# A state-space mixer: two of a batch's 32 products by C move from GpSimd to VectorE

**Profiler page.** How to read it: one execution, slowest core, us unless ns; L and a number is a source line. 1 busy time by engine, 2 the same in 40 slices (tenths; PEclk the granted TensorE clock), 3 DMA queues, 4 the chain that set the end, 5 groups by cost and what they waited for, 6 DMA issues and landing times. The chain is left out here.

```text
span 1359.1 us, 23653 instructions
## 1 busy us (share of the span) xinstructions
PE 844.0 (62%) x6997; PEld 668.5 (49%) x7044; DVE 927.9 (68%) x1460; ACT 827.7 (61%) x1601; POOL 997.9 (73%) x763
## 2 busy tenths in 40 slices
PE   4377787876877777778776512279999986800000
PEld 2165666656666566666665410137777774600000
DVE  2388998988989889899898747983333331245554
ACT  3678888897898878988866220377777773500000
POOL 2187999999899999999999720017777774367776
PEclk7689999998999999999989955559999997955555
DMA  8412405217043061250520059006767779844444
GB/s 276 64 63 2 126 1 84 71 28 127 1 29 125 10 108 38 29 125 1 68 87 28 0 175 335 0 16 194 205 203 203 205 188 122 139 150 128 131 131 120
DMA packets 156937, 140.56 MB, mean 103 GB/s; under 512 B 78057, under 2 KB 132778, under 8 KB 156594
## 3 DMA queue, kind: packets, MB, share of 16 engines
q1 hardware_dynamic: 141490, 97.46, 28.0%
q0 software_dynamic: 15360, 41.96, 14.2%
HBM read 103.28 MB, written 36.09 MB: 103 GB/s over the span
## 5 line engine op out<-in xcount | busy, mean ns | idle before, releaser
L907 DVE TENSOR_TENSOR_SCAN state<-decay,psum 128x512 f32<-128x512 f32 x512 | 580.1, 1200 | 43.0 <-PE psum L723 42.9
L373 POOL TENSOR_TENSOR state<-state,c_all 128x1024 f32<-128x1024 f32 x256 | 541.5, 2140 | 41.5 <-DVE state L907 27.1
L529 ACT ACTIVATE decay<-delta,a_neg 128x512 f32<-128x512 bf16 x512 | 337.5, 714 | 66.8 <-DVE state L907 60.5
L1283 POOL DMA_INDIRECT xg<-h_scratch,token_i x192 | 188.9, 984 | 183.7 <-POOLq L1034 110.8
L723 PE MATMUL psum<-ident_f,state 128*128 128x128 f32 x2048 | 284.3, 285 | 26.3 <-ACT y_tok L537 16.0
L711 PE MATMUL psum<-b_diag,duT 128*128 128x128 bf16 x2048 | 167.6, 228 | 151.1 <-DVE state L907 140.8
L723 PEld LDWEIGHTS psum<-ident_f,state 128*128 128x128 f32 x2048 | 234.4, 148 | 30.4 <-ACT y_tok L537 17.2
L711 PEld LDWEIGHTS psum<-b_diag,duT 128*128 128x128 bf16 x2048 | 127.9, 102 | 203.6 <-DVE state L907 179.3
L1299 DVE COPY w_buf<-weights_sb 128x512 f32 x192 | 85.1, 452 | 191.6 <-PE psum L1348 178.3
L1388 POOL DMA_INDIRECT y_gathered<-y_scratch,slot_i x128 | 121.7, 951 | 59.1 <-issue 38.4
L1341 PE MATMUL psum<-xT,w_buf 128*128 128x128 f32 x768 | 124.1, 286 | 17.0 <-ACT xT L1310 16.8
(11 more groups left out here) (160 smaller groups left out, 1034.1 us busy)
## 6 DMA issues: line engine op xcount, KB each, us to landing
y_scratch<-yb SPq DMA_DIRECT2D x192, 128.0 KB
b_diag<-diag_scratch SPq DMA_DIRECT2D x64, 256.0 KB, 5.4
c_all<-c_scratch SPq DMA_DIRECT2D x32, 512.0 KB, 5.0
weights_sb<-in_keys SPq DMA_DIRECT2D x4, 2048.0 KB, 18.1
weights_sb<-in_values SPq DMA_DIRECT2D x4, 2048.0 KB, 18.0
h_scratch<-h SPq DMA_DIRECT2D x8, 512.0 KB, 3.3
out_dram<-res SPq DMA_DIRECT2D x32, 128.0 KB, 1.7
x_all<-in_x SPq DMA_DIRECT2D x1, 3584.0 KB, 15.5
```

The source lines that it names most:

```text
L373: pool.tensor_tensor(st, st, c_all[:, 2 * g:2 * g + 2, :], ALU.mult).then_inc(pool_done, 1)
L529: ins = act.activation(decay[:, j % DA_RING, i, :], delta[:, c, :], ACT.Exp, scale=a_neg[:, c, n:n + 1])
L907: ins = dve.tensor_tensor_scan(state[:, j % H_RING, i, :], decay[:, j % DA_RING, i, :], scan_in[:, j % 2, i:2 * SEQ:2], 0.0, ALU.mult, ALU ...
L1283: pool.indirect_dma_start(xg[:, j % U, :], None, h2_dram, bass.IndirectOffsetOnAxis(ap=token_i[:, j:j + 1], axis=0)).then_inc(gathered[j % ...
```

**Timings so far.**

| what | value |
|---|---|
| time, median of 3 runs (lowest to highest) | 1362.06 us (1358.64 to 1366.4) |
| profiled execution: its own time, its span | 1360.9 us, 1359.1 us |
| busy over the span: GpSimd, VectorE, TensorE, ScalarE | 73%, 68%, 62%, 61% |
| 330 to 460 us (mixer): busy of 130.00 us, GpSimd, VectorE, ScalarE, TensorE | 121.41, 115.85, 108.05, 98.24 us |
| 460 to 590 us (mixer), the same | 125.18, 117.27, 112.08, 99.32 us |
| scans (L907), 512 of them, over the whole span | 580.1 us, 1200 ns each |
| products by C (L373), 256 of them | 541.5 us, 2140 ns each |

**Computes.**

```python
def step(h, inp):
    dt_t, u_t, B_t, C_t = inp
    dA = jnp.exp(dt_t[:, :, None] * A[None])
    dBu = (dt_t * u_t)[:, :, None] * B_t[:, None, :]
    h = dA * h + dBu
    y_t = jnp.sum(h * C_t[:, None, :], axis=-1)
    return (h, y_t)
...
y = y + x_conv * D_skip
y = y * _silu(z)
out = y @ out_proj_w.T
```

**Patch.** Behind its scans of steps 9 and 21, VectorE itself multiplies the pair by C, once it has seen its own scan done, and signals dve_done. GpSimd leaves these two steps out. TensorE's sums of the two steps wait for dve_done, and the counts of pool_done are made for 30 products a batch. The new semaphore is also entered in the list of names (left out here).

```diff
@@ -44,6 +44,8 @@
 ACT_LEAD = 3
 PE_LEAD = 2
 SUM_LAG = 2
+DVE_GROUPS = (9, 21)
+POOL_GROUPS = NG * CB - len(DVE_GROUPS)
 DT_CAP = 20.0
 
 
@@ -206,6 +208,10 @@
                 pe.wait_ge(copied, (body + rel) * per + k + 1)
                 return
 
+        def pool_count(j, b):
+
+            return POOL_GROUPS * b + j + 1 - sum(d <= j for d in DVE_GROUPS)
+
         def later(p):
 
             return not (isinstance(p, int) and p == 0)
@@ -279,7 +285,7 @@
                         for g in (2 * q, 2 * q + 1):
                             sp.wait_ge(scan_in_ready, GPB * b + 3 * NG + g + 1)
                             load_b(g, b + 1)
-                        sp.wait_ge(pool_done, GPB * b + 3 * NG + 2 * q + 2)
+                        sp.wait_ge(pool_done, pool_count(3 * NG + 2 * q + 1, b))
                         load_c(q, b + 1)
 
             sp.wait_ge(diag_cleared, 1)
@@ -374,7 +380,8 @@
 
             def body(b, par, has_prev, has_next):
                 for j in range(GPB):
-                    products(j, b)
+                    if j not in DVE_GROUPS:
+                        products(j, b)
                     if j == 0:
                         split_du(2, b, par)
                     if j == 13:
@@ -717,7 +724,10 @@
                 k, c, g = GPB * b + j, j // NG, j % NG
                 if g == 0 and (c > 0 or later(b)):
                     pe.wait_ge(y_copied, CB * b + c)
-                pe.wait_ge(pool_done, k + 1)
+                if j in DVE_GROUPS:
+                    pe.wait_ge(dve_done, len(DVE_GROUPS) * b + DVE_GROUPS.index(j) + 1)
+                else:
+                    pe.wait_ge(pool_done, pool_count(j, b))
                 for i in range(2):
                     for tt in range(TT):
                         ins = pe.matmul(y_ps[:, tt * P:(tt + 1) * P], state[:, j % H_RING, i, tt * P:(tt + 1) * P],
@@ -908,6 +918,13 @@
                                                  scan_in[:, j % 2, i:2 * SEQ:2], 0.0, ALU.mult, ALU.add)
                 ins.then_inc(scan_done, 1)
 
+            def products(j, b):
+                g = j % NG
+                st = state[:, j % H_RING, :, :]
+                dve.wait_ge(scan_done, GPB * b + j + 1)
+                dve.wait_ge(c_loaded[g // 2], 16 * (b + 1))
+                dve.tensor_tensor(st, st, c_all[:, 2 * g:2 * g + 2, :], ALU.mult).then_inc(dve_done, 1)
+
             def gate_y(c, b, par):
 
                 dve.wait_ge(yt_ready, CB * b + c + 1)
```

More of the change, by code:

```diff
@@ L159, in mixer @@
                  "room_ready exp_ready log_ready delta_ready du_step du_ready duT_ready duT_copied "
-                 "scan_in_ready decay_ready scan_done pool_done summed y_copied yt_ready yg_ready "
+                 "scan_in_ready decay_ready scan_done pool_done dve_done summed y_copied yt_ready yg_ready "
                  "o_ready o_scaled x1_ready stats2_passed stats2_step moments2_ready guess2_step guess2_ready factor2_step factors2_ready "
@@ L169, in mixer @@
          room_ready, exp_ready, log_ready, delta_ready, du_step, du_ready, duT_ready, duT_copied,
-         scan_in_ready, decay_ready, scan_done, pool_done, summed, y_copied, yt_ready, yg_ready,
+         scan_in_ready, decay_ready, scan_done, pool_done, dve_done, summed, y_copied, yt_ready, yg_ready,
          o_ready, o_scaled, x1_ready, stats2_passed, stats2_step, moments2_ready, guess2_step, guess2_ready, factor2_step, factors2_ready,
```

**Estimate beforehand.** GpSimd and VectorE share the mixer's bound; VectorE sets scan 20 to the next batch's scan 12. Adding 2.5 us a batch, less 0.54 and perhaps 0.3 us, nets 1.7 to 2 us, times 8: 14 to 16 us, 1377 us, range 1360 to 1386.

**Outcome.** Run time went up by 2.5%.

The changed kernel takes 1395.18 us (median of 4 runs, 1393.99 to 1397.12), the kernel before 1363.36 us beside it: a ratio of 1.0247 (95% interval 1.0225 to 1.0269), 32 us more. The forecast was slower, 1377 us, with a range up to 1386 us. The direction was right and the size half of what came. The profiled execution has a span of 1393.2 us, that of the kernel before 1359.1 us.

The account below looks back on a forecast made before the run.

Parts of the forecast that it names:

- GpSimd's relief: Mixer: 2 x 2.14 us a batch taken from GpSimd, all ahead of a wait for VectorE, shortens the path by nothing.
- The way to a faster kernel: VectorE's gaps before scans shrink 2.1 us per product shed; net 1 to 2 us a batch saved, about 1349 us; chance 0.15.
- The length of a product on VectorE: Each moved 1024-element product costs VectorE 1.2 to 1.3 us with the wait for its own scan, 2.5 us a batch.
- What is given back: Per batch, 0.54 us of the norm statistics' wait for the residual, and perhaps 0.3 us of gaps from late TensorE.
- late TensorE work: Gaps where TensorE comes late, of which perhaps 0.3 us a batch is given back.

**Why the prediction had the direction and not the size.**

- **Main cause.** The kernel became slower because VectorE sets the pace from scan 20 of a batch to scan 12 of the next, and its 16 new products lengthen just that stretch: 38.2 us of them in the trace after, 2.55 us of old waits given back, and the mixer's end 35.4 us later. Nearly half of the 38.2 us is VectorE standing until a GpSimd instruction has ended: 16 products of 1.23 us would be 19.7 us. With two products a batch still moved to VectorE, but at steps 21 and 22, where GpSimd was idle for 14 of the 16, they took 21.4 us and the kernel lost 22.0 us; as changed it lost 31.8 us.
- **GpSimd's relief is worth nothing: right, and for the reason given.** The forecast read GpSimd's 2.18 us of idle time ahead of product 13 as proof that its backlog is used up in every batch, and that whatever is taken from it ahead of that wait only makes the wait longer. With the products of steps 9 and 21 left out on both engines the kernel took 1363.35 us against 1360.92 us (ratio 0.9989 to 1.0034), though GpSimd had 34.2 us less to do; between 200 and 700 us its waits for the scans were 43.0 us, against 17.0 us before. The busy share was misleading in this: GpSimd was busy in 477.0 of those 500 us and VectorE in 449.8 us, and still it was VectorE that held the path where the products lay.
- **The way to a faster kernel: rightly kept small.** The forecast's rival was that GpSimd's backlog is the limit, so that VectorE's gaps in front of its scans shrink. They were 33.4 us between 200 and 700 us before and 35.9 us after, and 34.5 us with the two products left out on both engines.
- **The length of a product on VectorE: the step that failed.** The forecast took 1.2 to 1.3 us each, 2.5 us a batch, from the row of a 512-element operation (0.67 us). That figure is right for a free GpSimd: 1.23 us was measured in that case. But that row reads one of its inputs from PSUM, while the product reads both from SBUF, and where GpSimd is at work it stands until GpSimd's running instruction has ended and then takes 1.08 to 1.09 us more. The forecast had no term for that. Seven of the eight products of step 9 met GpSimd's residual and one a GpSimd product, and they took 2.68 to 3.44 us. The mean of all 16 was 2.39 us, 4.8 us a batch and 38.2 us in all, where the forecast had 20 us. With the residual left out, the product of step 9 fell from 3.3 to 1.23 us and the kernel from 1395 to 1376 us. Moving the product of step 21 alone cost 9.4 us, that of step 9 alone 23.7 us.
- The Trainium skill, "SBUF — State Buffer", section "Who interferes with whom", states that a VectorE instruction with two SBUF inputs contends with a GpSimd instruction that reads SBUF, and that in a contention the second to issue is blocked until the first has finished. The traces here agree in both directions (3.28 us beside the residual against 1.23 us; GpSimd's product 3.11 against 2.14 us). Put to the kernel before, where GpSimd's residual comes right behind product 8, it would have given each step 9 up to the residual's 2.37 us on top of 1.2 us. An estimate by that sentence would have been up to 3.6 us for step 9 in the seven batches with a residual, some 16 us more in all, and thus about 1393 us; 3.27 to 3.44 us were measured.
- The Trainium skill, "VectorE: DVE Perf Modes", section "The TRN2 errata — SBUF-src ops pay a fixed extra latency per instruction", gives (N + 151) / 0.96 ns for an fp32 tensor_tensor add of N elements, by which an estimate for 1024 elements is 1224 ns. The product here multiplies f32 states by a bf16 C, and its shortest in the changed kernel took 1225 ns, so the trace agrees.
- **What is given back: too much was put down.** The forecast gave back 0.54 us a batch for the wait of the norm's statistics for the residual. That was the largest of the seven such waits inside the batches, and their mean was 0.36 us. The 0.3 us a batch that was also to come back from late TensorE work did not come: VectorE's idle time up to the mixer's end fell from 75.3 to 73.3 us, which the 2.55 us of those waits account for. So the forecast gave back up to 6.7 us in all, and 2.55 us came.

**What to carry to other kernels.**

Before work is moved from GpSimd to VectorE, look at two things beside the busy shares: where GpSimd waits for VectorE (what was taken from it ahead of such a wait was worth nothing here), and what GpSimd runs at the moment in which VectorE is to read two SBUF operands. Count for that operation its own time plus what is left of GpSimd's instruction, or place it where GpSimd is idle; for an operation of 1024 elements that was 1.23 us against 3.3 us. A busy row whose length scatters between two such values may be a wait in disguise, so compare its end with the other engine's ends.

**What the runs showed of the hardware.**

- In the changed kernel 13 of VectorE's 16 products of 1024 elements, f32 by bf16 and both in SBUF, ended 1.08 to 1.09 us after the end of the GpSimd instruction that they had met (465.88 after 464.79 us, 411.77 after 410.69 us), and the three that met none took 1.23 us. The standing is shown as busy time.
- The scans, with one input in PSUM, took a mean of 1200 ns before and 1198 ns after, though GpSimd was busy for 477.0 of 500 us before: they did not stand for GpSimd.
- The blocking was mutual, and VectorE was let in between two GpSimd instructions that followed on each other. With an extra multiplication put behind GpSimd's product of step 19, that one ended at 412.15 us, VectorE's product, issued at 411.79 us, at 413.24 us, and GpSimd's next product, in the trace since 412.11 us, at 415.22 us: 3.11 us in place of 2.14 us.
